# A conditioned state-space block on one core: VectorE's program without its loop, and the C coefficients spread by ScalarE in place of GpSimd

## The chip, the cores and the metric

The kernel runs on one core of a Trainium2 chip. The metric is device time in microseconds, the lower the better; the median of several executions stands for a kernel. Its engines are TensorE (PE, matrix products), VectorE (DVE), ScalarE (ACT), GpSimd (POOL) and SyncE (SP, which here issues all transfers). Each runs its own program and waits for others on semaphores.

## The reference

Eight sequences of 512 tokens with 256 channels go through one block, in fp32. Cut to what matters:

```python
xr, gate = split(x @ W_in.T, 2)                 # 512 inner channels each
xr = xr + t_emb[:, None, :]
xc = silu(causal_conv4(xr) + b_conv)            # per channel, four taps
xn = layernorm(xc) * ln_g + ln_b
Bm, Cm, dt = split(xn @ W_xproj.T, 3)           # 16 states each
dt = tanh(dt @ W_dt.T + b_dt) * 0.01
Ad = 1 + dt * (-tanh(A_log))
Bd = Bm * min(norm(xn), 1)
h  = clip(h * Ad[:, :, None] + Bd[:, :, None] * xn[:, None, :], -10, 10)   # for each token in turn
y  = einsum('bd,bdh->bh', Cm, h) + D * xn
out = x + (y * silu(gate)) @ W_out.T
```

The recurrence over tokens can't be reordered because of the clip: 512 steps follow one another.

## The kernel before, in words

**Tiling.** The sequence is cut into 32 chunks of 16 tokens. A chunk's 8 x 16 = 128 token rows fill the 128 partitions for everything that is not the recurrence (projection, convolution, normalisation, coefficients, output). For the recurrence the 128 partitions are the 16 states times the 8 sequences, and a step works on 512 channels in two halves of 256.

**VectorE** carries the recurrence alone. A step is `scan_pre` twice (L543: `pre = h * ad + v`, one for each half) and `scan_clip` twice (L551: the clip of `pre` into `h`). In the first four steps of a chunk `v` comes from PSUM (`pv`, made by TensorE at L394 straight from the rounded weights), in the other twelve from `xv`. After the third step VectorE also makes the gated product of the chunk before (L559, `yg`). Before its loop it makes some constants.

**SyncE** stores the normalised rows of a chunk to a scratch in DRAM and loads them back, each row spread over the 16 states (`xv`, twelve steps a chunk, two buffers).

**ScalarE** does, in an order written out by hand in `pair`, for chunk k: the normalised rows of chunk k+2 (`xh`, L665), the window of chunk k+3 for the convolution (L628 to L631), the scaling of `xv` by the B coefficient for steps 5 to 15 (`scale_v`, L721, one activation of 512 elements a step), the spread of chunk k+1's token coefficients over the sequences (`spread_tokens`, L691, eight activations by the mask columns `rowmask`, into `zx`), copies for transposes (`xnT` L672, `ygT` L733), the row coefficients of chunk k+1 (`row_coef_out`, L702 `th` and L703 `bc`; `bc` holds B and C for each row and token), the sum of squares of chunk k+2 (L657), its scaled rows (`xn`, L682, which wait for GpSimd's `ncap`), the convolution's silu and statistics of chunk k+3 (L639 to L651) and the gate's silu (L727).

**GpSimd** does small things, also in a fixed order: the decay `ad` (L858), the norm's cap and root (L846 `sscap`, L850 `ncap`), the spread of the C coefficients for the next chunk (`spread_rows`, L865), and the variance's root (L834 to L840). `spread_rows` writes `cw`: for each row and token the C coefficient in the column of its sequence and zeros elsewhere (the zeros are written once at the start). One instruction of 128 elements a partition makes the whole tile. TensorE reads it as the weights of the y products.

**TensorE** does everything with products. Around the change: `y_group` (L414) is the product of `cw` and four steps of `h`; its first group of a chunk waits for `cw` (`s_cw`) and for the fourth step, its last stands at the head of the next chunk. `token_coef` (L371, for chunk k+1) waits for VectorE's second step of the chunk and feeds ScalarE's `spread_tokens`. `project` (L331) feeds the window.

**Loops.** Every engine has the same frame: a prologue, chunks 0 to 3 written out, a hardware loop (`Fori`) of 12 passes with two chunks each (chunks 4 to 27), and chunks 28 to 31 written out. In the loop the numbers that the semaphore waits ask for come from a register; written out they are constants.

```python
            with dve.Fori(MAIN.start, MAIN.stop) as i:     # range(2, 14)
                pair(i)
```

Of the kernel before, what the change touches and what calls it, by code (L numbers as in the profile page):

```python
# [21 lines left out]
ALU = mybir.AluOpType  # L22
ACT = mybir.ActivationFunctionType

NB, SEQ, DM = 8, 512, 256
DI, NS = 512, 16
T = 16
NCH = SEQ // T
# [5 lines left out]
MAIN = range(2, 14)  # L34
# [6 lines left out]
def from_chunk(i, k, first):  # L41

    return not isinstance(i, int) or 2 * i + k >= first
# [10 lines left out]
def bcast(ap, axis, n):  # L54

    ap = ap.unsqueeze(axis)
    shape = list(ap.shape)
    shape[axis] = n
    return ap.to_broadcast(shape)


def build(nc, d):
    with ExitStack() as ctx:
# [41 lines left out]
        rowmask, tsel, expo = part("rowmask"), part("tsel"), part("expo")  # L105
# [26 lines left out]
        bc = [sb(f"bc{j}", [128, 2, T]) for j in range(2)]  # L132
        ad = [sb(f"ad{j}", [128, T]) for j in range(2)]
        cw = [sb(f"cw{j}", [128, 4, 136]) for j in range(2)]
# [21 lines left out]
        s_zero = sem("s_zero")  # L156
# [34 lines left out]
        s_bc = sem("s_bc")  # L191
        s_ad = sem("s_ad")
        s_cw = sem("s_cw")
# [3 lines left out]
        s_yg = sem("s_yg")  # L197
# [22 lines left out]
        def num(i, k, per=1, more=0):  # L220

            return i * (2 * per) + (per * k + more)
# [309 lines left out]
        def _(dve):  # L532
# [28 lines left out]
            def pair(i, fixed=None):  # L561
                for k in range(2):
                    c = 4 if fixed is None else 2 * fixed + k
                    for s in range(T):
                        for e in range(2):
                            scan_pre(i, k, s, e)
                        for e in range(2):
                            scan_clip(i, k, s, e)
                        if s == 2 and c >= 1:
                            gated(i, k - 1)  # L570
# [32 lines left out]
            for m in range(MT):  # L603
                made = dve.tensor_scalar(ddiag[:, m, :], ident[:, :], dcol[:, m:m + 1], None, ALU.mult)
# [2 lines left out]
            dve.wait_ge(s_wdt, 1)  # L607
            dve.tensor_copy(wx[:, :, 2 * NS:], py[0][:, 0:NS * MT].rearrange("p (m n) -> p m n", m=MT)).then_inc(s_wx, 1)
            dve.wait_ge(s_zero, 3)
            pair(0, 0)  # L610
            pair(1, 1)
            with dve.Fori(MAIN.start, MAIN.stop) as i:  # L612
                pair(i)
            pair(14, 14)
            pair(15, 15)
            gated(15, 1)


# [1 line left out]
        def _(act):  # L620
# [13 lines left out]
            def conv_silu(i, k):  # L634
                act.wait_ge(s_cv, num(i, k, 1, 1))
                if from_chunk(i, k, 1):
                    act.wait_ge(s_xh, num(i, k))
                    act.wait_ge(s_vs, num(i, k))
                act.activation(xc[:, :], pc[:, :], ACT.Silu, accum_out=msum[:, :]).then_inc(s_xc, 1)  # L639
# [66 lines left out]
            def round_weights(i, k):  # L706

                act.wait_ge(s_zx, num(i, k, 1, 1))
                if from_chunk(i, k, 1):
                    act.wait_ge(s_v0, num(i, k))  # L710
                act.activation(w0[:, :], zx[:, 0, :, :].rearrange("p s b -> p (s b)"), ACT.Copy, scale=round0
                               ).then_inc(s_w0, 1)

            def scale_v(i, k, s):

                j, n = k % 2, s - DIRECT
                if n == 0:
                    act.wait_ge(s_bc, num(i, k, 1, 1))
                if n % 4 == 0:
                    act.wait_ge(s_xv[j][n // 4], turn(i, k, 64, 64))  # L720
                act.activation(xv[j][:, n, :], xv[j][:, n, :], ACT.Copy, scale=bc[j][:, 0, s:s + 1]).then_inc(s_v, 1)  # L721
# [19 lines left out]
            def pair(i, fixed=None):  # L741
                for k in range(2):
                    c = 4 if fixed is None else 2 * fixed + k
                    if c + 2 < NCH:
                        normal(i, k + 2)
                    if c + 3 < NCH:
                        window(i, k + 3)
                    if c >= 1:
                        scale_v(i, k, 5)
                    if c + 1 < NCH:  # L750
                        spread_tokens(i, k + 1)
                    if c >= 1:
                        scale_v(i, k, 6)
                    if c + 2 < NCH:
                        xn_by_channel(i, k + 2, pv[0])
                    if c >= 1:
                        scale_v(i, k, 7)
                        y_by_channel(i, k - 1)
                    scale_v(i, k, 8)
                    if c + 1 < NCH:  # L760
                        row_coef_out(i, k + 1)
                        round_weights(i, k + 1)
                    if c + 2 < NCH:
                        square(i, k + 2, pv[0])
                    scale_v(i, k, 9)
                    scale_v(i, k, 10)
                    if c + 2 < NCH:
                        xn_by_token(i, k + 2, pv[0])
                    scale_v(i, k, 11)
                    if c >= 1:  # L770
                        output(i, k - 1)
                    scale_v(i, k, 12)
                    scale_v(i, k, 13)
                    if c + 3 < NCH:
                        conv_silu(i, k + 3)
                        row_mean(i, k + 3)
                        row_variance(i, k + 3)
                    scale_v(i, k, 14)
                    scale_v(i, k, 15)
                    gate_silu(i, k)  # L780
                    if c + 1 < NCH:
                        scale_v(i, k + 1, 4)
# [16 lines left out]
            xn_by_token(0, 0, pv[0])  # L799
            row_coef_out(0, 0)  # L800
            round_weights(0, 0)
            conv_silu(0, 1)
            row_mean(0, 1)
            row_variance(0, 1)
# [23 lines left out]
        def _(pool):  # L828
# [28 lines left out]
                    pool.wait_ge(s_pre[1], read)  # L857
                pool.tensor_scalar(ad[k % 2][:, :], th[:, :], acol[:, 0:1], 1.0, ALU.mult, ALU.add).then_inc(s_ad, 1)  # L858

            def spread_rows(i, k):  # L860

                pool.wait_ge(s_bc, num(i, k, 1, 1))
                if from_chunk(i, k, 2):
                    pool.wait_ge(s_yg, num(i, k, 4, -4))
                pool.tensor_tensor(cw[k % 2][:, :, 0:128].rearrange("p r (q n) -> p r q n", q=4)[:, :, :, 0:NB],  # L865
                                   bcast(bc[k % 2][:, 1, :].rearrange("p (r q) -> p r q", r=4), 3, NB),
                                   bcast(bcast(rowmask[:, :], 1, 4), 1, 4), ALU.mult).then_inc(s_cw, 1)

            def pair(i, fixed=None):
                for k in range(2):  # L870
                    c = 4 if fixed is None else 2 * fixed + k
                    if c + 1 < NCH:
                        decay(i, k + 1)
                    if c + 2 < NCH:
                        cap_root(i, k + 2)
                    if c + 1 < NCH:
                        spread_rows(i, k + 1)
                    if c + 3 < NCH:
                        norm_root(i, k + 3)

# [4 lines left out]
            cap_root(0, 0)  # L885
            pool.wait_ge(s_acol, 2)
            decay(0, 0)
            pool.wait_ge(s_zero, 3)
            spread_rows(0, 0)
            norm_root(0, 1)  # L890
            cap_root(0, 1)
            norm_root(0, 2)
# [65 lines left out]
```

## Time and profile before

| | before |
|---|---|
| time, median of 3 runs | 705.37 us (703.18 to 706.01) |
| time of the profiled execution | 703.22 us |
| its span | 701.4 us, 17213 instructions |
| mean granted TensorE clock | 0.976 of full speed |
| ScalarE busy | 542.9 us (77%) |
| GpSimd busy | 116.3 us (17%) |
| DMA | 123.93 MB, mean 177 GB/s |

The span is the profiled execution from its first to its last instruction. A row of a timeline has the start in us from the span's start, the duration, the engine, the line of the code, the operation, what is written and read with its shape, and how many instructions of a kind are merged. In brackets stands how long the engine had been idle before, and what ended that. An instruction on VectorE or ScalarE may start before the one ahead has ended, so what an instruction costs its engine is the distance from its start to the next start.

### The profile page before, as it was taken

What the parts mean: (1) busy time and instruction counts of PE and PEld (TensorE: products, weight loads), DVE (VectorE), ACT (ScalarE), POOL (GpSimd) and SP (SyncE); (2) the same over time, 40 slices, a digit from 0 to 9 for tenths busy, and PEclk for the clock granted to TensorE, in tenths of its full rate; (3) what the DMA queues carried; (4) which work ended last, traced back from release to release, by engine and by line L of the source; (5) the groups of instructions that cost most, each with busy time, mean ns of one, the idle gap of its engine ahead of it and who ended that gap; (6) DMA issues with size and microseconds to landing.
All of it is one profiled execution on the core that took longest, in us unless ns stands there. A gap on an engine that the chain in (4) does not pass through costs nothing.

```text
span 701.4 us, 17213 instructions
## 1 busy us (share of the span) xinstructions
PE 642.3 (92%) x4465; PEld 422.3 (60%) x4465; DVE 655.8 (94%) x2117; ACT 542.9 (77%) x1348; POOL 116.3 (17%) x229
## 2 busy tenths in 40 slices
PE   7779999999999999999999999999999999987874
PEld 5666656665656666665656666565666565654432
DVE  6339999999999999999999999999999999999993
ACT  2768888877878988887888888788888888797640
POOL 0111333111011111101111111111111101132000
PEclk9989999999999999999999999999999999999787
DMA  5398976777876666687767788866656887556500
GB/s 140 90 227 224 232 194 173 201 183 187 217 192 180 170 181 181 187 209 197 189 168 179 173 196 198 211 189 169 178 175 193 187 217 190 183 157 177 156 9 8
DMA packets 75051, 123.93 MB, mean 177 GB/s; under 512 B 8544, under 2 KB 21112, under 8 KB 75016
## 3 DMA queue, kind: packets, MB, share of 16 engines
q1 hardware_dynamic: 75024, 123.62, 67.0%
q8 instruction: 11, 0.18, 0.1%
q14 instruction: 16, 0.13, 0.1%
HBM read 110.97 MB, written 12.58 MB: 176 GB/s over the span
## 4 chain that ended last, share of the span: by engine, by line
DVE 68%; issue 22%; PE 2%; ACT 1%; DVEq 0%; POOL 0%; POOLq 0%; ACTq 0%
DVE pre L543 44%; DVE h L551 23%; DVE yg L559 1%; PE pv L447 0%; PE py L414 0%; ACT xv L721 0%; PE py L403 0%; PE pv L371 0%; PE pv L444 0%; PE pc L342 0%; PE pv L434 0%; PE pv L356 0%; ACT xh L665 0%; PE pv L377 0%; DVEq L612 0%
## 5 line engine op out<-in xcount | busy, mean ns | idle before, releaser
L543 DVE SCALAR_TENSOR_TENSOR pre<-h,ad,xv 128x256 f32<-128x256 f32 x768 | 338.9, 482 | 14.1 <-ACT xv L721 13.2
L721 ACT ACTIVATE xv<-xv,bc 128x512 f32<-128x512 f32 x384 | 272.9, 747 | 0.8 <-DMA xv<-xn_scratch 0.8
L551 DVE TENSOR_SCALAR h<-pre 128x256 f32<-128x256 f32 x1024 | 255.6, 292 | 0.0
L414 PE MATMUL py<-h,cw 128*32 128x512 f32 x1024 | 139.3, 617 | 27.5 <-DVE h L551 27.4
L342 PEld LDWEIGHTS pc<-diag,xr 128*128 128x128 f32 x1024 | 122.1, 192 | 26.4 <-issue 24.3
L342 PE MATMUL pc<-diag,xr 128*128 128x128 f32 x1024 | 133.3, 279 | 1.7 <-DVE diag L581 1.2
L543 DVE SCALAR_TENSOR_TENSOR pre<-h,ad,pv 128x256 f32<-128x256 f32 x256 | 111.1, 476 | 12.8 <-PE pv L394 9.5
L691 ACT ACTIVATE zx<-pv,cols 128x48 f32<-128x48 f32 x256 | 54.1, 364 | 67.9 <-PE pv L371 67.8
L858 POOL TENSOR_SCALAR ad<-th,acol 128x16 f32<-128x16 f32 x32 | 18.2, 568 | 359.6 <-ACT th L702 357.4
L331 PEld LDWEIGHTS pg<-xt,win 128*128 128x128 f32 x512 | 59.6, 191 | 25.1 <-issue 23.6
L414 PEld LDWEIGHTS py<-h,cw 128*32 128x32 f32 x1024 | 20.5, 109 | 79.0 <-DVE h L551 66.1
L331 PE MATMUL pg<-xt,win 128*128 128x128 f32 x512 | 65.4, 281 | 1.3 <-ACT sg L727 0.7
L447 PE MATMUL pv<-wout,ygT 128*128 128x256 f32 x256 | 61.9, 386 | 0.0
L426 PE MATMUL pg<-win,xtb 128*128 128x512 f32 x128 | 60.5, 594 | 0.0
L447 PEld LDWEIGHTS pv<-wout,ygT 128*128 128x128 f32 x256 | 47.2, 195 | 5.3
L672 ACT ACTIVATE xnT<-pv,cols 128x128 f32<-128x128 f32 x124 | 48.1, 513 | 1.0 <-PE pv L356 0.8
L371 PE MATMUL pv<-wx,xnT 128*128 128x48 f32 x256 | 36.2, 286 | 12.4 <-DVE pre L543 12.3
L371 PEld LDWEIGHTS pv<-wx,xnT 128*128 128x128 f32 x256 | 32.7, 200 | 20.9 <-DVE pre L543 15.9
L628 ACT ACTIVATE xr<-pg 128x512 f32<-128x512 f32 x32 | 19.1, 597 | 29.0 <-PE pg L331 29.0
L377 PEld LDWEIGHTS pv<-cols,zx 128*128 128x128 f32 x192 | 23.8, 190 | 26.2 <-issue 26.1
L403 PE MATMUL py<-ddiag,xnT 128*128 128x128 f32 x256 | 38.7, 298 | 0.0
L394 PE MATMUL pv<-xn,w 32*128 32x512 f32 x256 | 37.0, 649 | 0.0
(77 smaller groups left out, 651.9 us busy)
## 6 DMA issues: line engine op xcount, KB each, us to landing
xv<-xn_scratch SPq DMA_DIRECT2D x384, 256.0 KB, 4.7
xn_scratch<-xn SPq DMA_DIRECT2D x32, 256.0 KB, 2.0
xt<-in_xT SPq DMA_DIRECT2D x32, 128.0 KB, 2.1
xtb<-in_xT SPq DMA_DIRECT2D x32, 128.0 KB, 2.1
out<-fin SPq DMA_DIRECT2D x32, 128.0 KB, 1.7
win<-in_w_in SPq DMA_DIRECT2D x2, 512.0 KB, 5.0
wout<-in_w_out SPq DMA_DIRECT2D x1, 512.0 KB, 5.7
rows<-in_rows SPq DMA_DIRECT2D x1, 100.0 KB
```

Of the source, the lines that this page charges most:

```text
L331: mm = pe.matmul(pg[:, 128 * m:128 * m + 128], win[:, kt, 128 * m:128 * m + 128], xt[k % 2][:, kt, :], start=(m == 0 and kt == 0), stop=(m ...
L342: pe.matmul(pc[:, 128 * m:128 * m + 128], xr[k % 2][:, m, 32 * n:32 * n + 128], diag[:, n, m, :], start=(n == 0 and m == 0), stop=False)
L371: mm = pe.matmul(pv[1][:, Z], xnT[k % 2][:, m, :], wx[:, m, :], start=(m == 0), stop=(m == MT - 1))
L403: mm = pe.matmul(py[k % 2][:, 128 * m:128 * m + 128], xnT[k % 2][:, m, :], ddiag[:, m, :], start=(m == 0), stop=False)
L414: mm = pe.matmul(py[k % 2][32 * q:32 * q + 32, :], c_of[:, 128 * r + 32 * q:128 * r + 32 * q + 32], h[:, (4 * r + q) % 8, :], start=False, ...
L426: mm = pe.matmul(pg[:, :], xtb[k % 2][:, kt, :], win[:, kt, DI:], start=(kt == 0), stop=(kt == KT - 1))
L447: mm = pe.matmul(pv[3][:, OUT], ygT[:, m, :], wout[:, m, :], start=False, stop=(m == MT - 1))
L543: dve.scalar_tensor_tensor(out=pre[:, half], in0=h[:, (s - 1) % 8, half], scalar=ad[k % 2][:, s:s + 1], in1=v[:, half], op0=ALU.mult, op1= ...
L551: dve.tensor_scalar(h[:, s % 8, half], pre[:, half], -CLIP, CLIP, ALU.max, ALU.min).then_inc(s_h[e], 1)
L672: made = act.activation(xnT[k % 2][:, m, :], bank[:, 128 * m:128 * m + 128], ACT.Identity, scale=gain[:, m:m + 1], bias=beta[:, m:m + 1])
L691: made = act.activation(zx[:, :, :, b], pv[1][:, Z].rearrange("p (n s) -> p n s", n=3), ACT.Copy, scale=rowmask[:, b:b + 1])
L721: act.activation(xv[j][:, n, :], xv[j][:, n, :], ACT.Copy, scale=bc[j][:, 0, s:s + 1]).then_inc(s_v, 1)
```

## The change

Two things change. VectorE's program has no loop any more: all 32 chunks are written out one after another. And `spread_rows` moves from GpSimd to ScalarE: in place of one GpSimd instruction of 128 elements there are eight activations of 16 elements, each by one column of the mask. It also moves in time: GpSimd made `cw` for chunk k+1 during chunk k, ScalarE makes it for chunk k during chunk k, behind the scaling of step 5 and ahead of the token spread. Chunk 0's is made in the prologue. The other engines keep their loops.

```diff
@@ vector
-            pair(0, 0)
-            pair(1, 1)
-            with dve.Fori(MAIN.start, MAIN.stop) as i:
-                pair(i)
-            pair(14, 14)
-            pair(15, 15)
+            for i in range(NCH // 2):
+                pair(i, i)
             gated(15, 1)
@@ scalar
+            def spread_rows(i, k):
+
+                act.wait_ge(s_bc, num(i, k, 1, 1))
+                if from_chunk(i, k, 2):
+                    act.wait_ge(s_yg, num(i, k, 4, -4))
+                for b in range(NB):
+                    made = act.activation(cw[k % 2][:, :, 0:128].rearrange("p r (q n) -> p r q n", q=4)[:, :, :, b],
+                                          bc[k % 2][:, 1, :].rearrange("p (r q) -> p r q", r=4), ACT.Copy,
+                                          scale=rowmask[:, b:b + 1])
+                made.then_inc(s_cw, 1)
@@ scalar, pair
                     if c >= 1:
                         scale_v(i, k, 5)
+                        spread_rows(i, k)
                     if c + 1 < NCH:
                         spread_tokens(i, k + 1)
@@ scalar, prologue
             row_coef_out(0, 0)
             round_weights(0, 0)
+            act.wait_ge(s_zero, 3)
+            spread_rows(0, 0)
             conv_silu(0, 1)
@@ gpsimd
-            def spread_rows(i, k):
-
-                pool.wait_ge(s_bc, num(i, k, 1, 1))
-                if from_chunk(i, k, 2):
-                    pool.wait_ge(s_yg, num(i, k, 4, -4))
-                pool.tensor_tensor(cw[k % 2][:, :, 0:128].rearrange("p r (q n) -> p r q n", q=4)[:, :, :, 0:NB],
-                                   bcast(bc[k % 2][:, 1, :].rearrange("p (r q) -> p r q", r=4), 3, NB),
-                                   bcast(bcast(rowmask[:, :], 1, 4), 1, 4), ALU.mult).then_inc(s_cw, 1)
@@ gpsimd, pair
-                    if c + 1 < NCH:
-                        spread_rows(i, k + 1)
@@ gpsimd, prologue
-            pool.wait_ge(s_zero, 3)
-            spread_rows(0, 0)
```

How this stands in the engines' programs is shown at two places.

VectorE before, from the end of chunk 3 into the loop's body. `pre` and `h` are the two halves of a step; rows without tiles are the branch, the waits and the register arithmetic behind them:

```order
L543 SCALAR_TENSOR_TENSOR pre<-h,ad,xv 128x256 x2
L551 TENSOR_SCALAR h<-pre 128x256 x2
L612 UNCONDITIONAL_BRANCH
L612 ISA
L539 REGISTER_ALU
L543 SCALAR_TENSOR_TENSOR pre<-h,ad,pv 128x256 x2
L548 REGISTER_ALU
L550 ISA
L551 TENSOR_SCALAR h<-pre 128x256 x2
L543 SCALAR_TENSOR_TENSOR pre<-h,ad,pv 128x256 x2
L548 REGISTER_ALU
L551 TENSOR_SCALAR h<-pre 128x256 x2
```

The same place in the change; the chunks simply follow one another:

```order
L543 SCALAR_TENSOR_TENSOR pre<-h,ad,xv 128x256 x2
L551 TENSOR_SCALAR h<-pre 128x256 x2
L543 SCALAR_TENSOR_TENSOR pre<-h,ad,pv 128x256 x2
L551 TENSOR_SCALAR h<-pre 128x256 x2
L543 SCALAR_TENSOR_TENSOR pre<-h,ad,pv 128x256 x2
L551 TENSOR_SCALAR h<-pre 128x256 x2
L543 SCALAR_TENSOR_TENSOR pre<-h,ad,pv 128x256 x2
L551 TENSOR_SCALAR h<-pre 128x256 x2
```

The branch, the waits as instructions of their own and the register arithmetic are gone from here to chunk 28.

ScalarE before, in the loop's body at the head of a chunk. The numbers behind names are buffers:

```order
L628 ACTIVATE xr1<-pg 128x4x128
L629 ACTIVATE xr1<-pg 128x4x3x24
L631 ACTIVATE xr0<-pg 128x4x3x8
L721 ACTIVATE xv0<-xv0,bc0 128x512
L688 REGISTER_ALU
L691 ACTIVATE zx<-pv1,cols 128x48 x8
L721 ACTIVATE xv0<-xv0,bc0 128x512
L672 ACTIVATE xnT0<-pv0,cols 128x128 x4
```

The same place in the change (lines have moved: L728 is what was L721, L687 what was L691):

```order
L624 ACTIVATE xr1<-pg 128x4x128
L625 ACTIVATE xr1<-pg 128x4x3x24
L627 ACTIVATE xr0<-pg 128x4x3x8
L728 ACTIVATE xv0<-xv0,bc0 128x512
L712 REGISTER_ALU
L714 ISA
L716 ACTIVATE cw0<-bc0,cols 128x4x4 x8
L687 ACTIVATE zx<-pv1,cols 128x48 x8
L728 ACTIVATE xv0<-xv0,bc0 128x512
L668 ACTIVATE xnT0<-pv0,cols 128x128 x4
```

Eight activations into `cw` stand between the scaling of step 5 and the token spread, with a wait and register arithmetic of their own. On GpSimd the instruction of L865 is gone from behind `ncap`, and nothing else has moved.

## Rows read from the trace of the kernel before

**Rows 1.** The page, parts 1 and 4: busy time, and the chain that ended last.
```profile
PE 642.3 (92%) x4465; PEld 422.3 (60%) x4465; DVE 655.8 (94%) x2117; ACT 542.9 (77%) x1348; POOL 116.3 (17%) x229
...
DVE 68%; issue 22%; PE 2%; ACT 1%; DVEq 0%; POOL 0%; POOLq 0%; ACTq 0%
```

**Rows 2.** VectorE's timeline, first state product of chunks 1, 4, 28, 31 (start us, us, instruction).
```profile
62.74 0.87 DVE L543 SCALAR_TENSOR_TENSOR pre<-h,ad,pv 128x256 f32<-128x256 f32 x2
...
122.48 0.87 DVE L543 SCALAR_TENSOR_TENSOR pre<-h,ad,pv 128x256 f32<-128x256 f32 x2
...
610.47 0.87 DVE L543 SCALAR_TENSOR_TENSOR pre<-h,ad,pv 128x256 f32<-128x256 f32 x2 [0.30 <-issue]
...
670.13 0.87 DVE L543 SCALAR_TENSOR_TENSOR pre<-h,ad,pv 128x256 f32<-128x256 f32 x2
```

**Rows 3.** VectorE's timeline inside the loop.
```profile
356.41 0.88 DVE L543 SCALAR_TENSOR_TENSOR pre<-h,ad,xv 128x256 f32<-128x256 f32 x2
...
357.85 0.87 DVE L543 SCALAR_TENSOR_TENSOR pre<-h,ad,xv 128x256 f32<-128x256 f32 x2
...
366.63 0.87 DVE L543 SCALAR_TENSOR_TENSOR pre<-h,ad,pv 128x256 f32<-128x256 f32 x2 [0.26 <-issue]
```

**Rows 4.** VectorE's timeline in chunk 28, written out.
```profile
618.21 0.88 DVE L543 SCALAR_TENSOR_TENSOR pre<-h,ad,xv 128x256 f32<-128x256 f32 x2
...
621.80 0.88 DVE L543 SCALAR_TENSOR_TENSOR pre<-h,ad,xv 128x256 f32<-128x256 f32 x2
...
623.00 1.04 DVE L543 SCALAR_TENSOR_TENSOR pre<-h,ad,xv 128x256 f32<-128x256 f32 x2
...
624.37 0.87 DVE L543 SCALAR_TENSOR_TENSOR pre<-h,ad,xv 128x256 f32<-128x256 f32 x2
...
627.95 0.87 DVE L543 SCALAR_TENSOR_TENSOR pre<-h,ad,xv 128x256 f32<-128x256 f32 x2
```

**Rows 5.** GpSimd's timeline, in the loop and in chunk 28.
```profile
357.30 0.48 POOL L865 TENSOR_TENSOR cw<-bc,cols 128x128 f32<-128x128 f32 x1
...
375.69 0.56 POOL L858 TENSOR_SCALAR ad<-th,acol 128x16 f32<-128x16 f32 x1 [11.69 <-ACT th L702]
...
619.46 1.29 POOL L858 TENSOR_SCALAR ad<-th,acol 128x16 f32<-128x16 f32 x1 [11.66 <-ACT th L702]
...
622.28 1.08 POOL L865 TENSOR_TENSOR cw<-bc,cols 128x128 f32<-128x128 f32 x1
```

**Rows 6.** ScalarE's timeline in chunk 16, in the loop.
```profile
367.00 0.73 ACT L721 ACTIVATE xv<-xv,bc 128x512 f32<-128x512 f32 x1
370.01 1.69 ACT L691 ACTIVATE zx<-pv,cols 128x48 f32<-128x48 f32 x8 [2.27 <-PE pv L371]
371.49 0.77 ACT L721 ACTIVATE xv<-xv,bc 128x512 f32<-128x512 f32 x1
372.11 1.55 ACT L672 ACTIVATE xnT<-pv,cols 128x128 f32<-128x128 f32 x4
...
375.42 0.49 ACT L711 ACTIVATE w<-zx,cols 128x128 f32<-128x128 f32 x1
375.71 0.69 ACT L657 ACTIVATE sqn<-pv 128x512 f32<-128x512 f32 x1
```

**Rows 7.** ScalarE's timeline in chunks 2 and 28, written out.
```profile
83.89 0.73 ACT L721 ACTIVATE xv<-xv,bc 128x512 f32<-128x512 f32 x1
85.93 1.69 ACT L691 ACTIVATE zx<-pv,cols 128x48 f32<-128x48 f32 x8 [1.31 <-PE pv L371]
...
94.50 0.69 ACT L682 ACTIVATE xn<-pv,ncap 128x512 f32<-128x512 f32 x1 [0.88 <-POOL ncap L850]
...
626.70 1.32 ACT L721 ACTIVATE xv<-xv,bc 128x512 f32<-128x512 f32 x2
```

**Rows 8.** TensorE's timeline, start of chunk 3.
```profile
104.72 1.06 PE L371 MATMUL pv<-wx,xnT 128*128 128x48 f32 x8 [0.32 <-DVE pre L543]
```

**Rows 9.** ScalarE's timeline in the ramp.
```profile
36.03 0.72 ACT L721 ACTIVATE xv<-xv,bc 128x512 f32<-128x512 f32 x1 [0.77 <-DMA xv<-xn_scratch]
```

## Prediction

> **What bounds the kernel now.** Three views were read, in this order: the page (who is busy, and the chain that ended last), VectorE's timeline (what one chunk costs it), and the timelines of ScalarE, GpSimd and TensorE in the same chunks (how near each is to becoming the bound). On the page VectorE is busy 94% of the span, and the chain that ended last lies on it for 68%, with another 22% as issue, the overlap and start gaps between its own instructions [rows 1]. TensorE's 92% looks similar but is not on the chain. So a chunk costs what VectorE needs for it, and the first question is how long that is.
>
> VectorE's own start times give it. The first state product of chunks 1, 4, 28 and 31 starts at 62.74, 122.48, 610.47 and 670.13 us [rows 2]. Chunks 4 to 27 run inside the hardware loop: 487.99 us for 24, or 20.33 us each. Chunks 28 to 30 are written out already: 59.66 us for 3, or 19.89 us each; chunks 1 to 3 take 59.74 us, 19.91 each. The instructions that compute are the same. The reader is to see that the program before already holds both versions of the first half of the change, side by side.
>
> **Part 1: the loop.** In the loop, a pass of two chunks carries a branch and the register arithmetic behind the waits. At the seam between passes VectorE stands idle for 0.26 us with the cause "issue" (it waits for nothing), at 366.63 [rows 3], where two neighbouring instructions otherwise overlap by about 0.08. The rest of the difference is spread over the steps. I do not price the pieces; I take the whole: 487.99 - 8 x 59.66 = 10.7 us, all on VectorE and so on the path. The loop entry at chunk 3 goes too: 59.74 - 59.66 = 0.1 us. A longer program has to be fetched from memory; the written-out chunks show no price for that, and I put it at nothing, since 8 of 32 chunks already run so. That cover is the regular 1.20 us step there from 621.80 to 623.00 [rows 4].
>
> **Part 2: the spread leaves GpSimd.** Once in each chunk a VectorE step is longer, at the time of GpSimd's spread: in the loop a step takes 357.85 - 356.41 = 1.44 us [rows 3] while GpSimd's cw runs from 357.30 for 0.48 us [rows 5]; written out it is 624.37 - 623.00 = 1.37 us against the 1.20 before it [rows 4], while cw runs from 622.28 for 1.08 us [rows 5]. The stall is 0.24 or 0.17 us. In the new kernel VectorE is written out everywhere, so what is left to win behind part 1 is 0.17 us per chunk, for the 24 loop chunks and the 6 others (1 to 3, 28 to 30): 30 x 0.17 = 5.1 us. The last chunk has no spread beside it and gains nothing. With it a chunk costs 19.89 - 0.17 = 19.72 us.
>
> These rows show a partial stall. The Trainium skill, page "SBUF — State Buffer", section "Who interferes with whom", has the port pair shared by VectorE and GpSimd as an exclusive lock: the later instruction waits for the whole of the earlier one. The trace shows a step longer by half of cw's time in the loop and by a sixth written out, and the sum goes by the trace; what the whole would give is rival F.
>
> **Part 3: the spread arrives on ScalarE.** Eight activations of 16 elements a partition, per chunk. The trace has no such form. From start to start a scaled copy of 512 elements out of SBUF takes 372.11 - 371.49 = 0.62 us, and one of 128 elements 375.71 - 375.42 = 0.29 us [rows 6]. A line through these gives 0.29 - 112 x 0.00086 = 0.19 us at 16 elements. Bounds: 0.185 below, the pitch of the eight token-spread copies (371.49 - 370.01, over 8), and 0.29 above, the 128-element copy itself. I take 0.19, nearest to the lower row, since the size is; so 1.5 us per chunk, 1.5 to 2.3 at the ends.
>
> Where do they lie? Behind the scaling of step 5, ahead of the token spread, which waits for TensorE and that in turn for VectorE's second step. In the loop ScalarE is idle there from 367.00 + 0.62 = 367.62 to 370.01, 2.39 us [rows 6], and 1.5 fits. But that is a loop chunk. With VectorE written out, the idle time is shorter: 85.93 - (83.89 + 0.62) = 1.42 us [rows 7], and with the step stall gone the window copy arrives 0.17 later against VectorE: 1.25 us. So the token spread starts 0.25 to 0.3 us late (1.05 at the upper bound). Queued behind it are the scalings of steps 6 to 15, the transposed copies that TensorE waits for and the sum of squares that GpSimd waits for. Next in line is a reserve: ScalarE is idle for 0.88 us ahead of xn, waiting for GpSimd's ncap, at 94.50 [rows 7]. It swallows 0.3, if ncap itself does not come later. What is left after it is the tightest place: the scaling of step 14 starts at 626.70, is done about 0.71 later (half of the pair's 1.32 and the overlap), at 627.41, and VectorE wants it at 627.95 [rows 4, 7]. That is 0.54 us of margin, 0.37 with the stall gone. I cost part 3 at nothing.
>
> The added wait on s_yg asks for groups finished two chunks ago, and the one on s_bc for a copy of the chunk before; neither stops ScalarE. Cw is wanted by the first y group, which also waits for the fourth step's state, behind the token projection on TensorE; it is ready before the token spread begins, so nobody waits for it. TensorE has 0.32 us idle per written-out chunk ahead of the token projection [rows 8]; a chunk shorter by 0.17 leaves 0.15. In the ramp the eight copies (1.5 us) come ahead of ScalarE's idle times there, of which the wait for the first loaded xv (0.77 us, at 36.03) is the last [rows 9]; behind it VectorE starts on loaded steps. I take nothing, with 1.5 us as the upper bound.
>
> **The sum.** 10.7 + 0.1 + 5.1 = 15.9 us off. The profiled execution was 703.2 us with a span of 701.4, so it would come to 687.3. Its time stands 2.2 us under the median of the runs, 705.4; against the median the result is 689.5 us, and that is my forecast.
>
> **The rivals.**
> **E, the stall stays.** Another GpSimd instruction takes the slot that cw left and holds VectorE as long. Against it: written out, ad runs from 619.46 for 1.29 us, and the three steps from 618.21 to 621.80 around it take 1.20 each [rows 4, 5]; only cw leaves a mark. Price: 5.1 us of the gain, 694.6 us.
> **F, more returns.** If the long step shows only part of what cw cost, and its whole 0.48 us a loop chunk come back in place of 0.24, another 24 x 0.24 = 5.8 us go: 683.7. Against it: the other steps of a loop chunk have nothing beside them that cw could have lengthened.
> **D, the loop was not VectorE's.** ScalarE, TensorE, GpSimd and SyncE keep their loops; if 20.33 is their pitch, only the stall goes: 24 x 0.24 + 6 x 0.17 = 6.8 us, so 698.6. Against it: VectorE's idle time at the seam names no releaser, and every wait that it has there was met long before.
> **B, ScalarE's lateness reaches VectorE.** At 0.25 us a copy the spread is 2.0 us, 0.75 more than the idle time; if none of it is swallowed ahead of xn, VectorE waits 0.75 - 0.37 = 0.38 us in each of 29 chunks, 11 us back: 700.5. At 0.29 it is 0.68 x 29 = 19.7 us: 709.
> **C, slower.** GpSimd's small instructions take longer when VectorE has no gaps: ad took 0.56 us in the loop and 1.29 written out [rows 5]. They seem to finish only at certain points of a VectorE step. Now all 32 chunks run so, and the sum of squares reaches GpSimd 0.3 us later. If ncap misses its point and finishes a whole step later (1.20 us), xn and all behind it are late by that, and VectorE waits for the scaling of step 14 for 1.20 - 0.37 = 0.83 us a chunk: 29 x 0.83 = 24.1 us back, 713.6 us. It decides from 0.37 us of lateness at xn on. Against it: ncap is already late in the written-out chunks and ScalarE's 0.3 us come earlier than the 0.88 of reserve. The same page of the Trainium skill says that whichever of the two starts first holds the pair, so this goes by its rule, and the trace agrees as far as the 1.29.
>
> **How the numbers follow.** Forecast 0.62; E 0.10; D 0.05; B 0.12; C 0.08; F 0.03. The likeliest case alone is 687 to 692, for the spread of the runs shown and 1.5 us of ramp. The range reaches from 686.5 (runs at the level of the profiled one, a little more returned) to 699, which takes in E, D and the milder half of B. A measurement tells about 0.5%, 3.5 us. Faster by more than that: the forecast, E, F, D and most of B, 0.86. Within: the upper part of B, 0.05. Slower: C and the top of B, 0.09.
>
> **What would show it.** In the new profile VectorE's chunks start 19.7 us apart from chunk 1 to the end, every step is 1.20 us, and no "issue" gap is left at even chunks. ScalarE's busy share rises by some 30 x 1.5 us over the shorter span; its idle time ahead of the token spread is all but gone; the wait ahead of xn is about 0.6. GpSimd's ad takes 1.3 us everywhere. I am wrong if VectorE waits for the scaled xv in regular chunks (B or C, told apart by how late ncap is), if a step of 1.37 stays (E), or if the pitch stays above 20 us with no wait named (D).

## The result, and the profile after

| | before | changed |
|---|---|---|
| median of 6 runs each | 705.07 us (703.18 to 706.04) | 699.52 us (696.57 to 700.41) |
| ratio | | 0.9916 (95%: 0.9892 to 0.994) |
| profiled execution, span | 703.22, 701.4 us | 700.41, 698.6 us |
| chunks 4 to 27 | 487.99 us, 20.33 each | 484.19 us, 20.17 each |

The kernel is 0.84% faster, by 5.6 us, where 15.9 were forecast. The time lies half a microsecond above the range. The profiled execution of the changed kernel is the slowest of its six, 0.9 us above their median.

The page of the changed kernel, part 1, the line that answers to the busy times of before [rows 1]:

```profile
PE 646.2 (92%) x4465; PEld 428.7 (61%) x4465; DVE 647.7 (93%) x2117; ACT 587.3 (84%) x1604; POOL 135.7 (19%) x197
```

ScalarE's busy time rose from 542.9 to 587.3 us, VectorE's fell by 8 us, GpSimd's rose from 116.3 to 135.7 although it has 32 instructions fewer. GpSimd's are longer: that is the first hint.

VectorE's timeline, the first state product of chunks 1, 4, 28 and 31, as in [rows 2]:

```profile
63.84 0.87 DVE L543 SCALAR_TENSOR_TENSOR pre<-h,ad,pv 128x256 f32<-128x256 f32 x2
...
123.00 0.87 DVE L543 SCALAR_TENSOR_TENSOR pre<-h,ad,pv 128x256 f32<-128x256 f32 x2
...
607.19 0.87 DVE L543 SCALAR_TENSOR_TENSOR pre<-h,ad,pv 128x256 f32<-128x256 f32 x2
...
666.95 0.87 DVE L543 SCALAR_TENSOR_TENSOR pre<-h,ad,pv 128x256 f32<-128x256 f32 x2
```

Chunks 1 to 3 take 59.16 us, 19.72 each, to the hundredth what was forecast. Chunks 4 to 27 were to take 24 x 19.72 = 473.3 and take 484.19: 10.9 us are lost there. The loss has a clear beginning. Chunks 1 to 6 take 19.70 to 19.73 us each (chunk 4 19.87). Of the 22 chunks from 7 to 28, 17 take 20.25 to 20.40 and five (8, 9, 10, 16 and 18) 19.98 or 19.99.

VectorE's timeline in chunk 12 (which starts at 282.77 us), steps 10, 11, 13 and 14 (the steps of a chunk are counted from 0):

```profile
295.30 0.87 DVE L543 SCALAR_TENSOR_TENSOR pre<-h,ad,xv 128x256 f32<-128x256 f32 x2
...
296.99 0.88 DVE L543 SCALAR_TENSOR_TENSOR pre<-h,ad,xv 128x256 f32<-128x256 f32 x2 [0.41 <-ACT xv L728]
...
299.38 0.88 DVE L543 SCALAR_TENSOR_TENSOR pre<-h,ad,xv 128x256 f32<-128x256 f32 x2
...
300.75 0.88 DVE L543 SCALAR_TENSOR_TENSOR pre<-h,ad,xv 128x256 f32<-128x256 f32 x2
```

The step of 295.30 should be followed after 1.20 us; 1.69 pass, and VectorE stood idle for 0.41 of them, waiting for a scaled `xv` of ScalarE, that of step 11. Between 299.38 and 300.75 another 0.17 are lost, at step 14, whose scaling is late as well. ScalarE in the same chunk:

```profile
284.46 0.73 ACT L728 ACTIVATE xv<-xv,bc 128x512 f32<-128x512 f32 x1
285.08 1.71 ACT L716 ACTIVATE cw<-bc,cols 128x16 f32<-128x16 f32 x8
286.67 1.68 ACT L687 ACTIVATE zx<-pv,cols 128x48 f32<-128x48 f32 x8
...
291.82 0.35 ACT L698 ACTIVATE th<-pv,cols 128x16 f32<-128x16 f32 x1
...
292.92 1.43 ACT L728 ACTIVATE xv<-xv,bc 128x512 f32<-128x512 f32 x2
295.59 0.69 ACT L678 ACTIVATE xn<-pv,ncap 128x512 f32<-128x512 f32 x1 [1.24 <-POOL ncap L860]
296.17 0.71 ACT L728 ACTIVATE xv<-xv,bc 128x512 f32<-128x512 f32 x1
```

The eight copies into `cw` take 286.67 - 285.08 = 1.59 us. The token spread follows without a pause. Then, at 295.59, ScalarE starts `xn` after 1.24 us idle, waiting for GpSimd's `ncap`. The scaling of step 11 begins at 296.17 and ends some 0.7 later, just when VectorE starts. Over the whole run the waits are, who waited for whom, us in total, times and longest:

```profile
ACT xn L678 <- POOL ncap L860: 29.1, 30, 1.2
...
DVE pre L543 <- ACT xv L728: 18.1, 22, 7.4
```

Of the 18.1 us of VectorE 12.6 lie in five waits of the ramp, the 7.4 among them. The other 17 waits, 5.5 us in all, are one in each of the 17 long chunks; with the late starts too short to be counted as idle they are the loss. So the late one is `ncap`, and GpSimd's timeline says why. First chunk 5, a good one (start 142.87), then chunk 12:

```profile
152.16 0.98 POOL L868 TENSOR_SCALAR ad<-th,acol 128x16 f32<-128x16 f32 x1 [10.53 <-ACT th L698]
153.11 0.45 POOL L856 TENSOR_SCALAR sscap<-ss 128x1 f32<-128x1 f32 x1
153.70 1.00 POOL L860 TENSOR_TENSOR ncap<-sscap,cols 128x1 f32<-128x1 f32 x1
...
292.34 1.11 POOL L868 TENSOR_SCALAR ad<-th,acol 128x16 f32<-128x16 f32 x1 [10.65 <-ACT th L698]
293.41 0.85 POOL L856 TENSOR_SCALAR sscap<-ss 128x1 f32<-128x1 f32 x1
294.41 1.00 POOL L860 TENSOR_TENSOR ncap<-sscap,cols 128x1 f32<-128x1 f32 x1
```

In chunk 5 ad starts 9.29 us into the chunk and ends at 10.27; sscap and ncap behind it end at 10.7 and 11.83. In chunk 12 ad starts at 292.34 - 282.77 = 9.57, is through at 10.68, and ncap at 12.64, 0.8 later than in chunk 5. The three sit in one queue, and within the chunk only ncap is awaited.

Why chunk 7 is the first shows in the chunk before. `xn` of chunk 6 (which starts at 162.57 us), and `ad` of chunk 7 (start 182.29):

```profile
174.59 0.69 ACT L678 ACTIVATE xn<-pv,ncap 128x512 f32<-128x512 f32 x1 [0.70 <-POOL ncap L860]
...
191.74 1.22 POOL L868 TENSOR_SCALAR ad<-th,acol 128x16 f32<-128x16 f32 x1 [10.53 <-ACT th L698]
```

In chunk 6 ad starts at 9.31 and ncap is on time (through at 11.85), but xn starts at 12.02, 0.15 later than in chunk 5. ScalarE's loop begins its body at the even chunks, and experiment 6 shows that this delay goes with the loop. The next window is late by as much, and in chunk 7 ad starts at 9.45, past the last start, 9.31, from which it was through by 10.29.

### The profile page after: what moved, and what is told of

Same layout as the page of the kernel before. It is cut to its first block and busy times, and to the rows that moved or that the text cites. A ratio compares the mean times of both kernels' runs of the same rounds, so it can differ in the third digit from the quotient of the medians.

```text
span 698.6 us, 16968 instructions
## 1 busy us (share of the span) xinstructions
PE 646.2 (92%) x4465; PEld 428.7 (61%) x4465; DVE 647.7 (93%) x2117; ACT 587.3 (84%) x1604; POOL 135.7 (19%) x197
## 5 line engine op out<-in xcount | busy, mean ns | idle before, releaser
L543 DVE SCALAR_TENSOR_TENSOR pre<-h,ad,xv 128x256 f32<-128x256 f32 x768 | 334.8, 476 | 20.1 <-ACT xv L728 18.1
L728 ACT ACTIVATE xv<-xv,bc 128x512 f32<-128x512 f32 x384 | 272.6, 746 | 0.0
L551 DVE TENSOR_SCALAR h<-pre 128x256 f32<-128x256 f32 x1024 | 248.4, 283 | 0.0
L342 PEld LDWEIGHTS pc<-diag,xr 128*128 128x128 f32 x1024 | 124.4, 195 | 26.0 <-issue 24.3
L342 PE MATMUL pc<-diag,xr 128*128 128x128 f32 x1024 | 135.8, 282 | 1.4 <-ACT xr L627 1.2
L868 POOL TENSOR_SCALAR ad<-th,acol 128x16 f32<-128x16 f32 x32 | 32.8, 1025 | 338.6 <-ACT th L698 327.7
L687 ACT ACTIVATE zx<-pv,cols 128x48 f32<-128x48 f32 x256 | 53.7, 362 | 8.0 <-PE pv L371 8.0
L716 ACT ACTIVATE cw<-bc,cols 128x16 f32<-128x16 f32 x256 | 54.6, 322 | 0.0
L844 POOL TENSOR_SCALAR vare<-vsum 128x1 f32<-128x1 f32 x32 | 17.5, 546 | 153.0 <-ACT sqv L647 153.0
L678 ACT ACTIVATE xn<-pv,ncap 128x512 f32<-128x512 f32 x31 | 21.4, 689 | 28.3 <-POOL ncap L860 28.3
```

The source lines that it names most:

```text
L342: pe.matmul(pc[:, 128 * m:128 * m + 128], xr[k % 2][:, m, 32 * n:32 * n + 128], diag[:, n, m, :], start=(n == 0 and m == 0), stop=False)
L543: dve.scalar_tensor_tensor(out=pre[:, half], in0=h[:, (s - 1) % 8, half], scalar=ad[k % 2][:, s:s + 1], in1=v[:, half], op0=ALU.mult, op1= ...
L551: dve.tensor_scalar(h[:, s % 8, half], pre[:, half], -CLIP, CLIP, ALU.max, ALU.min).then_inc(s_h[e], 1)
L687: made = act.activation(zx[:, :, :, b], pv[1][:, Z].rearrange("p (n s) -> p n s", n=3), ACT.Copy, scale=rowmask[:, b:b + 1])
L716: made = act.activation(cw[k % 2][:, :, 0:128].rearrange("p r (q n) -> p r q n", q=4)[:, :, :, b], bc[k % 2][:, 1, :].rearrange("p (r q) - ...
```

## The experiments

All were timed beside runs of the kernel before on the same chip, whose medians were 703.8, 704.1 and 705.6 us in the three sets; so ratios are what is compared. The change itself has 0.9916.

**1. VectorE written out, nothing else.** The spread stays on GpSimd.

```diff
--- before.py
-            pair(0, 0)
-            pair(1, 1)
-            with dve.Fori(MAIN.start, MAIN.stop) as i:
-                pair(i)
-            pair(14, 14)
-            pair(15, 15)
+            for i in range(NCH // 2):
+                pair(i, i)
```

> VectorE written out, the spread left on GpSimd as before. Theory (a chunk costs VectorE 19.89 us written out with GpSimd's spread beside it, and ScalarE has 1.4 us to spare): 705.1 - 10.8 = 694.3 us, chunks 4 to 27 at 19.89 us, a step of 1.37 us in each, no wait for xv. Rival (the 20.33 us of the loop chunks come from the other engines' loops): 705 us, chunks at 20.3. Second rival (GpSimd's instructions miss their point as they do in the change, even without the spread on ScalarE): 698 to 700 us with waits for xv.

Measured: 694.11 us against 703.77, ratio 0.9852 (0.9829 to 0.9876). VectorE's timeline, chunks 4 and 28:

```profile
123.73 0.87 DVE L543 SCALAR_TENSOR_TENSOR pre<-h,ad,pv 128x256 f32<-128x256 f32 x2
...
601.58 0.87 DVE L543 SCALAR_TENSOR_TENSOR pre<-h,ad,pv 128x256 f32<-128x256 f32 x2
```

24 chunks in 477.85 us, 19.91 each. The other engines' loops cost nothing, rival D falls, and part 1 is worth what it was priced at (487.99 - 477.85 = 10.1 us). This half of the change alone is faster than the whole change. A few steps, in this kernel and in all the written-out ones below, are 0.14 to 0.17 us longer with no wait named (chunk 4 is 20.03 us here, chunk 18 20.05), some 0.5 us in all. They are there in experiment 10 too, where no engine has a loop; their cause was not shown.

**2. The spread on ScalarE, VectorE's loop kept.**

```diff
--- after.py
-            for i in range(NCH // 2):
-                pair(i, i)
+            pair(0, 0)
+            pair(1, 1)
+            with dve.Fori(MAIN.start, MAIN.stop) as i:
+                pair(i)
+            pair(14, 14)
+            pair(15, 15)
```

> The spread on ScalarE, VectorE's loop kept. Theory (in the loop GpSimd gets in quickly, ad 0.3 to 0.6 us, and ScalarE has 2.4 us idle ahead of the token spread): the step stall of 0.24 us goes and nothing comes in its place, 705.1 - 24 x 0.24 - 6 x 0.17 = 698.3 us, ncap ready before xn wants it, no wait for xv. Rival (eight more activations are too much for ScalarE whatever VectorE does): 703 us or more, with waits of VectorE for xv in the loop chunks.

Measured: 698.96 us against 703.77, ratio 0.9927 (0.9909 to 0.9944). Chunks 4 to 27 take 482.31 us, 20.10 each, 5.7 less than before; VectorE waits for xv four times, all in the ramp. So while VectorE keeps its loop eight more activations are not too much for ScalarE, and the stall is worth its 0.24 us. The halves give 1.5% and 0.7% alone, and 0.8% together: the loss is in the combination.

**3. The change, with GpSimd's order turned.**

```diff
--- after.py
 gpsimd, pair
-                    if c + 1 < NCH:
-                        decay(i, k + 1)
                     if c + 2 < NCH:
                         cap_root(i, k + 2)
+                    if c + 1 < NCH:
+                        decay(i, k + 1)
```

> The change, but on GpSimd the norm's cap and root (sscap, ncap) go ahead of the decay ad. Theory (ScalarE's lateness makes ad miss its point, sscap and ncap queue behind it and come 0.8 us late, xn with them): without ad ahead of them sscap and ncap keep their old times, xn starts near 11.9 us into a chunk, chunks are 19.72 us and the time is 689.5 us. Rival (ScalarE's own work, 1.5 us more, is the bound and GpSimd only fills its idle time): 699.5 us as the change, xn just as late.

Measured: 687.05 us against 703.77, ratio 0.9758 (0.9737 to 0.9778). VectorE's timeline, chunks 4 and 28, and GpSimd's in chunk 12 (start 279.65):

```profile
121.61 0.87 DVE L543 SCALAR_TENSOR_TENSOR pre<-h,ad,pv 128x256 f32<-128x256 f32 x2
...
595.33 0.87 DVE L543 SCALAR_TENSOR_TENSOR pre<-h,ad,pv 128x256 f32<-128x256 f32 x2
...
289.53 0.42 POOL L856 TENSOR_SCALAR sscap<-ss 128x1 f32<-128x1 f32 x1 [12.15 <-ACT sqn L653]
290.10 1.01 POOL L860 TENSOR_TENSOR ncap<-sscap,cols 128x1 f32<-128x1 f32 x1
290.69 0.83 POOL L868 TENSOR_SCALAR ad<-th,acol 128x16 f32<-128x16 f32 x1
```

24 chunks in 473.72 us: 19.74 each, and all but three at 19.72. ScalarE does the same work as in the change, in the same order. Ncap now ends at 291.11, 11.46 us into the chunk, 1.2 us earlier than in the change, and ad, which nobody wants before the next chunk, goes behind it. (As ad overlaps ncap in these rows, GpSimd's durations are to be read as time until the instruction was through.) The rival is out: ScalarE's work was not the bound.

**4. The change, with the copies split.**

```diff
--- after.py
-            def spread_rows(i, k):
+            def spread_rows(i, k, part=range(NB)):
...
-                for b in range(NB):
+                for b in part:
...
-                made.then_inc(s_cw, 1)
+                if part[-1] == NB - 1:
+                    made.then_inc(s_cw, 1)
...
                         scale_v(i, k, 5)
-                        spread_rows(i, k)
+                        spread_rows(i, k, range(4, NB))
...
                     scale_v(i, k, 10)
+                    if c + 1 < NCH:
+                        spread_rows(i, k + 1, range(0, 4))
```

> The change, but four of the eight spread copies go ahead of the token spread and four into ScalarE's wait ahead of xn in the chunk before. Same work on ScalarE. Theory: the token spread is on time (0.8 us into 1.25 idle), th and ad with it, the other 0.8 us lie in the 0.87 us wait for ncap; chunks 19.72 us, 689.5 us. Rival (ScalarE's sum of work is the bound): 699.5 us as the change. If the four copies ahead of xn don't fit, xn is late by some 0.1 us and the time still near 690.

Measured: 688.42 us against 703.77, ratio 0.9783 (0.9756 to 0.981), and 473.73 us for chunks 4 to 27. GpSimd's order is that of the change. In chunk 12 (start 278.94):

```profile
287.87 0.56 POOL L871 TENSOR_SCALAR ad<-th,acol 128x16 f32<-128x16 f32 x1 [10.00 <-ACT th L698]
```

Ad starts at 8.91 to 8.93 us into chunks 4 to 27, is through at 9.5 or at the latest 10.29, and no longer gets in the way. Two different cures, one on each engine, give the same 19.72 us.

**5. All eight copies ahead of xn.**

```diff
--- after.py
                         scale_v(i, k, 5)
-                        spread_rows(i, k)
...
                     scale_v(i, k, 10)
+                    if c + 1 < NCH:
+                        spread_rows(i, k + 1)
```

> The change, but all eight spread copies (1.55 us, for the next chunk) go into ScalarE's wait ahead of xn, none ahead of the token spread. Theory: th, ad and ncap keep their old times (ncap done 11.85 us into a chunk or earlier), xn is late by about 1.55 - 0.87 = 0.7 us because of ScalarE alone, and with a margin of 0.37 us at step 14 VectorE waits about 0.3 us a chunk: 20.0 us each, 703.8 - 7.5 = 696 us. In the two runs with a good order xn started 0.25 us earlier in the loop than written out; if that holds here the wait is under 0.1 us and the time 690.

Measured: 698.43 us against 704.07, ratio 0.991 (0.988 to 0.994); chunks of 19.95 and 20.09 us in turn, 20.02 on average. Here ncap is on time (at 11.85 us into a chunk at the latest) and xn starts at 12.31 to 12.45 because ScalarE is at its copies; its row in chunk 12 (start 285.71) names no wait:

```profile
298.16 0.75 ACT L678 ACTIVATE xn<-pv,ncap 128x512 f32<-128x512 f32 x1
```

Chunks 4 to 27 take 480.64 us. Against the 473.72 of experiment 3 that is a loss of 6.9 us, where the change loses 10.5, and it has another cause: what counts is when xn starts, whoever delays it. The expected 20.0 us a chunk holds, the time comes out 2.4 us above the 696 derived from it, and the hope of 690 in the last sentence fails.

**6. ScalarE written out too.**

```diff
--- after.py
 scalar
-            pair(0, 0)
-            pair(1, 1)
-            with act.Fori(MAIN.start, MAIN.stop) as i:
-                pair(i)
-            pair(14, 14)
-            pair(15, 15)
+            for i in range(NCH // 2):
+                pair(i, i)
```

> The change, with ScalarE's program written out as well. Theory (a threshold: in chunks 1 to 6 ad still made its point with th 0.3 us late, and the 0.14 us by which xn started later in the loop's even chunks pushed it over in chunk 7): without ScalarE's loop th stays near 8.79 us, ad ends at 10.28, ncap at 11.84, all chunks 19.72 us, 688 us. Rival (the lateness builds up slowly from chunk to chunk whatever the sequencer adds, or ScalarE's work is the bound): chunks of 20.0 to 20.4 us again from chunk 7 or somewhat later, 696 to 699 us.

Measured: 691.63 us against 704.07, ratio 0.9812 (0.9787 to 0.9838). The profiled execution took 695.91 us and is the slowest of the four; the fastest took 689.89. In it chunks 4 to 13 take 19.72 us (4 and 9 19.87), and from chunk 14 to 28 20.26, but for three of 19.85 to 19.99. That execution is close to the rival, which put the start at chunk 7 or somewhat later; the median lies between the two expectations. How far the other executions got before the first bad chunk is not known. GpSimd's timeline of the last good chunk, 13 (start 300.45), and the first bad one, 14 (start 320.17):

```profile
309.75 0.98 POOL L864 TENSOR_SCALAR ad<-th,acol 128x16 f32<-128x16 f32 x1 [10.38 <-ACT th L698]
310.70 0.45 POOL L852 TENSOR_SCALAR sscap<-ss 128x1 f32<-128x1 f32 x1
311.29 1.00 POOL L856 TENSOR_TENSOR ncap<-sscap,cols 128x1 f32<-128x1 f32 x1
...
329.48 1.37 POOL L864 TENSOR_SCALAR ad<-th,acol 128x16 f32<-128x16 f32 x1 [10.39 <-ACT th L698]
330.81 0.85 POOL L852 TENSOR_SCALAR sscap<-ss 128x1 f32<-128x1 f32 x1
331.81 1.01 POOL L856 TENSOR_TENSOR ncap<-sscap,cols 128x1 f32<-128x1 f32 x1
```

VectorE's clips in chunk 13 and its next products in chunk 14, and TensorE's projection at the end of chunk 14:

```profile
310.18 0.48 DVE L551 TENSOR_SCALAR h<-pre 128x256 f32<-128x256 f32 x2
...
330.31 0.87 DVE L543 SCALAR_TENSOR_TENSOR pre<-h,ad,xv 128x256 f32<-128x256 f32 x2
...
339.15 2.02 PE L331 MATMUL pg<-xt,win 128*128 128x128 f32 x16 [0.96 <-ACT sg L734]
```

This is the clearest picture of the mechanism. Ad starts 9.30 us into chunk 13 and 9.31 into chunk 14, practically the same, and takes 0.98 us once and 1.37 the other time: it is through at 10.28 or at 10.68, and nowhere between. Sscap behind it then takes 0.85 in place of 0.45, and ncap ends 0.8 us later, at 12.65 in place of 11.84. GpSimd's instructions come through at certain points of VectorE's steps: in chunk 13 the two clips end at 310.66 and ad at 310.73, in chunk 14 the first half of the products (0.47 us) ends at 330.78 and ad at 330.85, 0.07 behind an end both times. Why it finishes there and not in between, these rows don't show. From there on it keeps itself up: xn is late, so is the gate's silu behind it, TensorE's projection waits for that (0.96 us), the window of the next chunk comes 0.26 us later, the token spread with it, and ad starts at 9.57, where it misses the point for certain. ScalarE's loop is thus not needed to tip it over; it does so earlier, by putting ad 0.14 us past the edge in chunk 7, where without it ad sits on the edge from chunk to chunk. The kernel runs with no reserve at all at this place, and which chunk falls is a matter of hundredths.

**7. One copy of eight moved.** Experiment 4 with `range(1, NB)` ahead of the token spread and `range(0, 1)` ahead of xn.

```diff
--- after.py (with the split of experiment 4)
-                        spread_rows(i, k)
+                        spread_rows(i, k, range(1, NB))
...
+                        spread_rows(i, k + 1, range(0, 1))
```

> The change, with one of the eight spread copies (0.2 us) moved to ScalarE's wait ahead of xn, seven left. Theory (a threshold: ad makes its point when it starts at 9.30 us and misses it at 9.31, and once missed it stays so): th comes 0.2 us earlier, at 8.6 us, the loop's 0.14 us no longer push ad over, all chunks 19.72 us, 688 us. Rival (the loss goes with the amount of lateness): an eighth of the loss goes, 697 to 698 us.

Measured: 689.3 us against 705.62, ratio 0.9779 (0.9761 to 0.9798), 473.72 us for chunks 4 to 27. GpSimd's timeline in chunk 12 (start 281.31):

```profile
290.42 1.18 POOL L871 TENSOR_SCALAR ad<-th,acol 128x16 f32<-128x16 f32 x1 [10.18 <-ACT th L698]
291.56 0.45 POOL L859 TENSOR_SCALAR sscap<-ss 128x1 f32<-128x1 f32 x1
292.15 1.00 POOL L863 TENSOR_TENSOR ncap<-sscap,cols 128x1 f32<-128x1 f32 x1
```

Ad starts 9.11 us into the chunk (some 9.24 in most of the odd ones), 0.07 to 0.2 before the edge, and in chunks 1 to 29 is through at 10.27 to 10.29 each time. One activation of 0.2 us moved gives back all of the 10.5 us. The loss does not go with the amount of lateness; it is a threshold.

**8. Both cures.** Experiments 3 and 4 in one.

```diff
--- after.py (with the split of experiment 4)
-                    if c + 1 < NCH:
-                        decay(i, k + 1)
                     if c + 2 < NCH:
                         cap_root(i, k + 2)
+                    if c + 1 < NCH:
+                        decay(i, k + 1)
```

> Cap and root ahead of the decay on GpSimd, and the spread copies split four and four. Theory: VectorE is the only bound in either alone (19.72 us a chunk), so the two together give nothing more: 687 to 688 us, the difference to the better of the two within the noise. It would be lower only if either still had waits in regular chunks.

Measured: 688.77 us against 704.07, ratio 0.9772 (0.9748 to 0.9797). Nothing more, as expected.

**9. Sixteen copies.** Experiment 3 with eight more copies, into a spare tile that nobody reads.

```diff
--- after.py (with the order of experiment 3)
...
+                if from_chunk(i, k, 1):
+                    act.wait_ge(s_cw, num(i, k))
+                for b in range(NB):
+                    act.activation(spare[:, b, :], bc[k % 2][:, 1, :], ACT.Copy, scale=rowmask[:, b:b + 1])
                 for b in range(NB):
```

> Cap and root ahead of the decay, and eight more copies of the same size, into a spare tile, ahead of the eight: 16 in all, 3.1 us of ScalarE. It adds work whose output is not used. Theory (ScalarE then really is the bound: 18.5 us of work a chunk with eight copies, 20.1 with sixteen, and its forced waits of 0.3 to 0.9 us stay): chunks of 20.3 to 20.9 us, 703 to 720 us. Rival (ScalarE had spare time for much more, and only the order on GpSimd mattered): 19.72 us a chunk, 688 us.

Measured: 746.4 us in a single run, chunks of 20.9 to 22.7 us. ScalarE in chunk 12 (start 306.84):

```profile
308.63 0.73 ACT L733 ACTIVATE xv<-xv,bc 128x512 f32<-128x512 f32 x1
309.24 1.69 ACT L719 ACTIVATE spare<-bc,cols 128x16 f32<-128x16 f32 x8
310.83 1.71 ACT L721 ACTIVATE cw<-bc,cols 128x16 f32<-128x16 f32 x8
312.41 0.90 ACT L688 ACTIVATE zx<-pv,cols 128x48 f32<-128x48 f32 x4
```

The price is 1.59 us per eight, as before. The token spread now starts 5.57 us into the chunk, 2.3 late, and VectorE waits 69 times for xv, 60.2 us in all. That is more than the 703 to 720 us that the sum of work had given. A likely reason is that the copies sit ahead of scalings which VectorE wants soon, so that their lateness is passed on; it was not taken apart. ScalarE has room for eight copies behind the turned order and not for sixteen.

**10. Everything written out.** Experiment 3 with all five engines written out.

```diff
 (tensor, scalar, gpsimd and sync)
-            with pe.Fori(MAIN.start, MAIN.stop) as i:
-                pair(i)
...
+            for i in range(NCH // 2):
+                pair(i, i)
```

> Cap and root first, and every engine's program written out. Theory: VectorE's 19.72 us a chunk is the bound and the other engines' loops cost it nothing, so 687 to 688 us, as with the loops. If the loops of TensorE or ScalarE still cost something in the ramp or at the end, 1 to 3 us less. If five programs fetched at once disturb each other, a step here and there is longer by some 0.15 us, and the time 688 to 690.

Measured: 687.39 us against 705.62, ratio 0.9745 (0.9721 to 0.9768). Chunks 4 to 27 take 473.74 us against 473.72 of experiment 3, so the other loops cost nothing. Its interval overlaps that of experiment 3, whose one moved line is the smaller change.

**11. The kernel before, with GpSimd's order turned.** The control for experiment 3.

> The kernel before, with cap and root ahead of the decay on GpSimd and nothing else. Theory: in it ncap was never late enough to matter, so the order gives nothing: 704 us, within 0.5%. If the order itself were worth what it gave in the change (12 us), it would be 692; if ad ahead of cw in the queue makes cw stall another step, still 704.

Measured: 702.32 us against 705.62, ratio 0.9957 (0.9938 to 0.9977). The order alone gives 0.4%, where in the changed kernel it gave 1.6 (from 0.9916 to 0.9758). It is not quite nothing: chunks 4 to 27 take 486.09 us, 1.9 less, because cw now starts 0.4 us later and stalls VectorE for 0.17 in place of 0.24.

## Why the prediction was wrong

**Part 1 was right**: 10.7 us priced, 10.1 measured alone. **Part 2 was right**: the good chunks are 19.72 us in every kernel that has cw on ScalarE and VectorE written out (experiment 5, late for another reason, has none), and the stall is gone with cw (E and F fall; a good chunk costs what the sum said, and no more came back). **The price of the spread was right**: 1.5 us priced, 1.59 measured.

**What failed is the last step of part 3**, "It swallows 0.3, if ncap itself does not come later", and with it "I cost part 3 at nothing". The reserve of 0.88 us is not one: it is a wait for ncap, and ncap depends on ScalarE's own lateness through th, ad and GpSimd's queue. The token spread was 0.33 us late, against 0.25 to 0.3 forecast, and ad with it; for six chunks the reserve swallowed it, just as said. Then the 0.14 us of ScalarE's loop came on top, ad missed its point in chunk 7, ncap came 0.8 us later and xn with it, and of the gain 10.5 us were gone in chunks 4 to 27 (484.19 against the 473.72 of experiment 3). Without that loop (experiment 6) the same happened at chunk 14, by a hundredth.

**Rival C named this mechanism** and was given 0.08. Three of its terms were off. It counted a whole step, 1.20 us; ncap comes 0.8 late. It placed the wait at step 14; most of it is at step 11, whose scaling stands right behind xn (0.35 or 0.49 us), and 0.17 follow at step 14: 0.54 or 0.68 in 17 chunks, and 0.26 in the five where ncap was through sooner, against 0.83. And it let the price be decided "from 0.37 us of lateness at xn on", when what decides is ad's start, whose edge lies 0.32 us behind its time in a written-out chunk of the kernel before (8.99, against 9.31). With 0.25 to 0.3 us forecast and 0.33 found, that left a few hundredths or none: whether ad would make its point could not be told from the sum, and that it held for six chunks was as much luck as that it broke in the seventh. Its cost in 22 chunks (7 to 28), not 29, and less than priced in each, left a gain of 5.6 us where C as priced had made the kernel slower.

The Trainium skill, "SBUF — State Buffer", section "Who interferes with whom", says, for VectorE's two-port modes, that whichever of VectorE and GpSimd issues first has the shared pair for the whole instruction while the other blocks. The small instructions of GpSimd that take 0.28 or 1.29 us for the same work agree with blocking. On VectorE's side the rows can't decide it: cw's row of 1.08 us cost VectorE 0.17, but GpSimd's rows run until the instruction is through and hold its own waiting, so how long cw held the pair isn't shown.

**The ramp** took 1.1 us more in the profiled run (chunk 1 starts at 63.84 against 62.74). It can't be read as a price: in the other kernels that start lies between 61.3 and 65.4 (67.5 with sixteen copies), with and without the copies (62.44 in experiment 3 has them, 64.07 in experiment 1 does not), and TensorE's clock differs. Busy time by stretch of the changed kernel (PE, weight loads, VectorE, ScalarE, GpSimd, then the granted clock, the DMA share and GB/s):

```profile
22.00:28.00 6.00, 5.88 (x29) 5.59 (x28) 0.00 (x0) 3.63 (x14) 0.80 (x2) 0.50 0.01 3
44.00:49.00 5.00, 2.20 (x18) 2.23 (x19) 0.64 (x3) 2.77 (x10) 0.94 (x3) 0.96 0.55 143
```

From 22 to 28 us the granted clock is 0.50, the lower level of 1.2 GHz, while TensorE makes the first chunk's coefficients for which VectorE waits; in the kernel before it was 1.00 in that stretch and 0.50 from 44 to 49 us. What part of the spread of the runs comes from there was not tried.

## What to carry to other kernels

An idle time ahead of an instruction is a reserve only if what it waits for does not depend on the work that is to fill it; follow the wait back once before counting it. Where VectorE has hardly a gap, as here, GpSimd's small instructions finish in steps: being late by a hundredth cost 0.8 us in experiment 6, so put first in its queue what others wait for, and keep off the edge by some tenths. And when an idle time is to be filled, splitting the work over two of them costs one line and may be worth more than the work itself.

## What was not expected of the hardware

GpSimd's ad, 16 elements a partition, took 0.28, 0.56, 0.98, 1.11, 1.29 or 1.37 us, among others, by when it started against VectorE's steps; with VectorE written out and ad ahead in the queue, it was through at about 9.5, 10.28 or 10.68 us into a chunk and nowhere between. A chain over four engines latched on to this: once ad had missed the earlier point, it missed it in every chunk up to 28.
